# Closing each attention half one step earlier, and moving the rounding work beside it

## The edit

The close of a half moves from step 10 to step 9 of the half, and with it `den_hi` (8 to 7) and `den_lo` (9 to 8). The rounding of the `m` parts on ScalarE moves from steps 6, 12, 20 to 3, 11, 19, and their remainders on GpSimd from 8, 17, 22 to 6, 14, 22. The rounding of value parts on ScalarE moves from 19, 22 to 17, 21, and their remainders on GpSimd from 20, 23 to 18, 23. No instruction is added or removed. The close of the last half (`TD_LAST`) stays.

```diff
-TD = 10
+TD = 9
 TD_LAST = 6
...
-M_HI_AT = {6: (0, 2), 12: (1, 0), 20: (1, 1)}
-M_AT = {8: (0, 2), 17: (1, 0), 22: (1, 1)}
+M_HI_AT = {3: (0, 2), 11: (1, 0), 19: (1, 1)}
+M_AT = {6: (0, 2), 14: (1, 0), 22: (1, 1)}
...
-NAT_HI_AT = {19: (0, 1), 22: (2,)}
-NAT_LO_AT = {20: (0, 1), 23: (2,)}
+NAT_HI_AT = {17: (0, 1), 21: (2,)}
+NAT_LO_AT = {18: (0, 1), 23: (2,)}
```

## The computation

```python
x = _layernorm(x + attn(x))                       # 16 heads of 16
x = _layernorm(x + xattn(x, ctx))                 # the bulk of the work, below
x = _layernorm(x + ffn(x))                        # 256 -> 1024 -> 256, gelu
# xattn: x (16, 56, 256), ctx (16, 1500, 128), 16 heads of 128
q = rmsnorm((x @ Wq).reshape(B, Sq, H, D), gq)
k = rmsnorm((ctx @ Wk).reshape(B, Skv, H, D), gk)
v = (ctx @ Wv).reshape(B, Skv, H, D)
attn = softmax(einsum('bqhd,bkhd->bhqk', q, k) / sqrt(D))
out = einsum('bhqk,bkhd->bqhd', attn, v).reshape(B, Sq, H * D) @ Wo
```

## Where the time went without the edit

| | before |
|---|---|
| median of 3 runs | 1287.86 us |
| the profiled execution | 1287.56 us, span 1285.8 us |
| PE busy | 1245.1 us (97%) |
| DVE busy | 1144.4 us (89%) |
| POOL busy | 1062.7 us (83%) |
| ACT busy | 973.5 us (76%) |
| in the window 600 to 675 us: PE, DVE, POOL, ACT busy | 74.20, 73.06, 72.03, 63.79 us |
| one phase in mid-kernel (first Newton step on POOL, 603.65 to 667.55 us) | 63.9 us |
| chain that ended last | POOL 58%, PE 18%, issue 17%, DVE 5% |

### Its profile

One profiled execution on the slowest core, in us unless ns is written; L12 is line 12 of the kernel. 1 busy time (PEld: TensorE's weight loads), 2 busy tenths in 40 slices (PEclk: granted clock), 3 DMA queues, 4 the chain that ended last, 5 costly groups with the idle time before them and its releaser, 6 DMA issues.

```text
span 1285.8 us, 24031 instructions
## 1 busy us (share of the span) xinstructions
PE 1245.1 (97%) x6024; PEld 956.8 (74%) x6024; DVE 1144.4 (89%) x4434; ACT 973.5 (76%) x4019; POOL 1062.7 (83%) x937
## 2 busy tenths in 40 slices
PE   8889999999999999999999999999999999999998
PEld 5767657677777777777777777777777777778787
DVE  5865679999999999999999999999999999986755
ACT  2667887888888888888888888888888888853442
POOL 5744462899999999999999999999999999998730
PEclk9999999999999999999999999999999999999999
DMA  7050140101010101010101110111111111030300
GB/s 261 35 201 1 58 181 23 57 23 52 23 50 25 50 25 49 25 49 26 49 27 47 29 45 29 45 29 45 30 45 29 45 29 45 1 114 2 142 1 29
DMA packets 34106, 66.55 MB, mean 52 GB/s; under 512 B 3056, under 2 KB 22640, under 8 KB 32176
## 3 DMA queue, kind: packets, MB, share of 16 engines
q1 hardware_dynamic: 32976, 64.66, 15.0%
q10 hardware_dynamic: 992, 0.36, 0.1%
HBM read 56.89 MB, written 8.13 MB: 51 GB/s over the span
## 4 chain that ended last, share of the span: by engine, by line
POOL 58%; PE 18%; issue 17%; DVE 5%; ACT 1%; DMA 1%; POOLq 0%; DVEq 0%; ACTq 0%
POOL xa_den L1225 24%; POOL probs_r L1239 10%; POOL xa_scores L1214 7%; POOL xa_ctx_m L1175 3%; PE om_ps L1597 3%; POOL xa_den L1232 3%; POOL xa_q_lo L1149 3%; POOL ctxT_lo L1155 2%; PE xq_ps L636 2%; POOL xa_nat_r L1245 2%; PE xa_o_ps L1590 1%; POOL xa_den_lo L1199 1%; POOL xa_lg L1165 1%; PE sa_ps L407 1%; PE xq_ps L615 1%
## 5 line engine op out<-in xcount | busy, mean ns | idle before, releaser
L1323 ACT ACTIVATE xa_k_ps<-xa_k_ps 125x128 f32<-125x128 f32 x1536 | 400.4, 261 | 75.4 <-PE xa_k_ps L1498 73.3
L1388 DVE CUSTOM_DVE_ANT_0 xa_k_ps<-xa_k_ps,xa_ctx_m 125x128 f32<-125x128 f32 x1536 | 397.1, 318 | 16.0 <-PE xa_k_ps L1508 15.7
L1323 ACT ACTIVATION_READ_ACCUMULATOR xa_k_ps<-xa_k_ps 125x1 f32 x1536 | 284.5, 185 | 0.0
L1225 POOL TENSOR_TENSOR xa_den<-probs,xa_den 125x896 f32<-125x896 f32 x128 | 271.2, 2119 | 3.3 <-ACT probs L1306 3.1
L1306 ACT ACTIVATE probs<-xa_scores 125x896 f32<-125x896 f32 x192 | 182.3, 950 | 106.4 <-issue 70.2
L1424 DVE TENSOR_TENSOR xa_scores<-xa_s_ps,xa_rk 125x448 f32<-125x448 f32 x384 | 235.8, 614 | 15.6 <-PE xa_s_ps L1498 15.6
L1507 PE MATMUL xa_k_ps<-wk_parts,xa_ctxT_hi 128*125 128x512 f32 x384 | 206.9, 539 | 13.4 <-ACT xa_k_ps L1323 11.1
L1388 DVE DVE_READ_ACCUMULATOR2_ANT xa_ss<- 125x1 f32 x1536 | 210.7, 137 | 0.0
L1239 POOL TENSOR_TENSOR probs_r<-probs,xa_p_hi 125x896 fp32r<-125x896 f32 (+1 forms) x96 | 198.4, 2067 | 0.6
L1399 DVE TENSOR_TENSOR xa_max_ps<-xa_scores,xa_max_ps 125x448 f32<-125x448 f32 x320 | 196.5, 614 | 0.0
L1590 PE MATMUL xa_o_ps<-probs,xa_ctx_nat 125*128 125x448 f32 x396 | 181.5, 539 | 0.0
(11 more groups left out here) (193 smaller groups left out, 2614.1 us busy)
## 6 DMA issues: line engine op xcount, KB each, us to landing
xa_ctx_m<-in_ctx SPq DMA_DIRECT2D x48, 250.0 KB
xa_ctx_nat<-in_ctx SPq DMA_DIRECT2D x16, 750.0 KB
ctxT_in<-in_ctxT SPq DMA_DIRECT2D x84, 125.0 KB, 2.1
qo<-in_xo_w SPq DMA_DIRECT2D x1, 2048.0 KB, 15.6
qo<-in_xq_w SPq DMA_DIRECT2D x1, 2048.0 KB, 15.7
vo_scratch<-qo SPq DMA_DIRECT2D x2, 1024.0 KB, 4.0
w_parts_scratch<-ws_hi SPq DMA_DIRECT2D x2, 1024.0 KB, 5.9
w_parts_scratch<-ws_lo SPq DMA_DIRECT2D x2, 1024.0 KB, 7.4
```

The costliest lines, as they stand in the source:

```text
L1225: pool.tensor_tensor(den2[:, :, :], probs_pair(y), so_far, ALU.add).then_inc(den_done, 1)
L1323: last = act.activation(cols, cols, ACT.Square, scale=MEAN ** 0.5, accum_out=ss[:, j // 2, head:head + 1])
L1388: form = dve.tensor_tensor_reduce(cols, cols, ctx_m[:, j // 2, :], 2 * MEAN, 0.0, ALU.mult, ALU.add, ss[:, j // 2, head:head + 1])
```

## A guess before measuring

The prediction took GpSimd, busy 72.03 of 75 us, to bound the kernel mid-kernel. Removing its wait before den_lo gave 4 to 5 us, with 0 to 1 us lost: 1287.9 less 4, about 1284 us, range 1276 to 1292.

## Timing with the edit

New time over old: 1.0125, so slower.

| | before | after |
|---|---|---|
| median | 1287.96 us (1287.56 to 1288.26) | 1303.98 us (1303.68 to 1304.5) |
| ratio, 95% interval | | 1.0125 [1.0107, 1.0143] |
| span of the profiled execution | 1285.8 us | 1302.7 us |
| one phase on POOL, first Newton step to the next but one | 603.65 to 667.55: 63.90 us | 612.93 to 678.02: 65.09 us |
| POOL, DVE, ACT busy in that phase | 61.16, 61.96, 53.78 us | 61.10, 62.37, 53.66 us |

A forecast was written before the change was run, and what follows sets the result against it.

The forecast's parts named there:

- a loop with ScalarE through the score shift of step 10 and ctxT_hi: Mid-kernel, ScalarE waits 1.66 us for GpSimd's shift, then makes ctxT_hi, for which GpSimd waits 23.9 us in 25 waits.
- this loop should stay as it is: GpSimd-ScalarE loop: nothing ahead of step 10's score shift on GpSimd is taken away, so no change was expected there.
- the squares of step 9 would end some 2 us later: On ScalarE, Ln and Exp (0.55 and 0.58 us) before two exponentials, waiting for the denominator's matmul, delay the squares 2 us.
- a stall of TensorE at step 11: TensorE stands about 1.4 us at step 11, counted as moved from step 1, losing 0 to 1 us of the gain.
- The strongest way to the other side: TensorE's step 11 stall isn't absorbed: a quarter microsecond in each of 30 halves, 7.5 us, about 1295 us; slower had chance 0.23.
- The gain of 4 us: GpSimd's 0.33 us wait before den_lo vanishes as den_hi comes earlier; over about 15 phases, 4 to 5 us.
- mere moves: On GpSimd, den_lo, the m remainders and the value remainders only change places before the step 10 shift; no cost given.

## Review

### Why the prediction was wrong

**The main cause.** The kernel is slower by 16 us because ScalarE became late in the first half of each phase, where it had no slack. The loop is this: GpSimd shifts a pair of score tiles by their maximum, ScalarE takes their exponentials and, further down its queue, makes ctxT_hi, the rounded part of the next context tiles, and GpSimd waits for ctxT_hi to form the remainder, ctxT_lo. GpSimd's wait for ctxT_hi before step 12 grew from 1.30 to 2.91 us a phase, while its work stayed at 61.1 us. Two pieces do it. The close of a half (the sum and reciprocal of the softmax denominator) at step 9 puts Ln, and a 1.53 us wait for the denominator's matmul, in front of two exponentials that could have run meanwhile; with the close alone moved the kernel took 1296.5 us, and with the same move but Ln and Exp behind those exponentials on ScalarE 1287.98 us, as before. And the 0.6 us rounding of an m part (a piece of the context that VectorE multiplies with) at step 11 stands in front of the exponential on which ctxT_hi waits; moved alone from 12 to 11 it took the kernel before from 1288.16 to 1293.64 us, with the wait up from 1.30 to 1.81 us. The close alone raised that wait by 1.07 us, and in the changed kernel the rounding put back to step 12 lowered it by 0.54 us, which together are the 1.61 us. In time that last step gave back only 2 us (1302.11 us), as GpSimd's wait in the second half rose from 0.61 to 0.94 us: there ScalarE began its exponential 0.41 us after the shift instead of 0.08. How the 16 us divide over the entries stays open.

**What held.** The prediction began with GpSimd, busy 72.03 of 75 us, in a loop with ScalarE through the score shift of step 10 and ctxT_hi. After the change GpSimd's named waits are 3.52 us a phase where they were 2.28, 1.24 us more in a phase that grew by 1.19, and in the nine kernels whose traces are read the phase less these waits is 61.5 to 61.7 us, while the phase goes from 63.90 to 65.26 us. Any queue with constant work and no other wait would give such a sum, so it needs the other engines beside it, and their named waits don't follow the time. Between 300 and 1100 us TensorE's matmuls waited 25.5 us for ScalarE after the change (1303.98 us) and 2.9 us with the value tables put back (1303.76 us), its weight loads 51.4 and 43.6 us, and GpSimd's waits for ctxT_hi were 42.7 us in both. VectorE's waits were 21.1 us before (1287.96 us) and 21.0 us with the rounding put back to step 12 (1302.11 us). Busy times don't settle it, as TensorE's, whose ends are modelled, is 63.12 of 63.90 us in the phase before. By the Trainium skill, page "Perfetto Trace Analysis", section "Identifying the Most-Contended Engine", one would look for the engine with the highest occupancy. In this trace VectorE (61.96 of 63.90 us) stands above GpSimd (61.16), so occupancy alone doesn't name the queue whose waits made the difference.

**The step that failed: "this loop should stay as it is".** It followed from GpSimd's side only, that nothing ahead of the shift was added or removed there. The slack of ScalarE was read in the second half, where it stood 1.66 us waiting for GpSimd's shift of the scores. There GpSimd makes a 1.3 us m remainder between its addition to the denominator and the shift. The first half has none, and in the trace of before ScalarE began that exponential at 657.37 us, right behind the shift's end at 657.28: slack about 0.1 us. The prediction itself said that the squares of step 9 would end some 2 us later, which in the first half had to make that exponential late; with the close alone moved it began 1.2 us after the shift's end, and the wait for ctxT_hi rose from 1.30 to 2.37 us. In the trace after the change ScalarE ran Ln at 661.03 us, Exp at 661.61 and only then the first exponential, at 662.09, its order in the program. By the Trainium skill, page "PSUM — Partial Sum Buffer", section "Engine vs sequencer instructions", ScalarE's queue is strictly first in, first out, and this trace agrees.

**The delay was priced at the wrong engine.** The prediction looked for it as a stall of TensorE at step 11, 1.4 us, and counted it as moved there from step 1, where TensorE stood 0.74 us for ScalarE already. After the change TensorE's matmuls stood only 0.39 us there, in the second half, and none at step 1. Their longest stall, 1.70 us a phase, lay elsewhere, behind ScalarE's wait for the value part, and it did not set the time: with the value tables put back it was gone and the kernel took 1303.76 us. What counted was ctxT_hi, further down the same ScalarE queue, which the prediction didn't follow. The strongest way to the other side, "the stall isn't absorbed", was near in kind and sized at 7.5 us against the 16 measured.

**The gain of 4 us wasn't there.** The prediction took 0.33 us a phase off, GpSimd's wait before den_lo, the remainder of the denominator. That wait did vanish. Yet with the close moved and ScalarE's order mended, where nothing else was lost, the kernel took 1287.98 us against 1288.16: GpSimd's 0.33 us before den_lo turned into 0.38 us more before ctxT_lo. By that kernel's trace the denominator's matmul, a step earlier, stood 0.47 us for VectorE on TensorE's queue, the projection behind it came 0.48 us later, and ScalarE waited for it before it could reach its exponential. That this wait holds the gain back is read from the trace; no run removes it. The wait taken off GpSimd would have been worth its length only if the engines that feed it had come earlier by as much.

**Two entries were counted as mere moves.** The rounding at step 11 was not named. The second of the two value parts rounded at step 17 needs the buffer that the product of step 18 frees, and ScalarE's queue runs ahead into a wait of 2.6 us. What the moved value tables cost depends on the rest: nothing in the whole change (1303.76 us with them put back, against 1303.98), 4.4 us with the close moved and the m tables as before (1300.92 against 1296.5), and 20 us on the kernel before (1308.26), because there den_hi, the rounded denominator, comes late to GpSimd, which stands 1.36 us for it. The parts don't add up: the close alone costs 8 us, the values alone 20, both tables together 21, and all together 16.

### What to carry to other kernels

Before moving a piece that waits on another engine, list what stands behind it in the same queue and measure the slack of each half or stage by itself, from the end of what it waits for to its start; a slack read in one half doesn't hold for the other. If a piece must go a step earlier, put it behind the work that is already ready: here that order was worth 8 us. Here the costs of such moves didn't add (8, 20 and 21 us for parts of a change that cost 16), so each entry is to be timed with the others as they will be.

### What the runs showed that was not expected

A rounding of 0.6 us, placed one step earlier in a queue that is idle for 16% of the phase (ScalarE, 53.78 of 63.90 us busy), cost 5.5 us in all. And closing a step earlier, a loss of 8 us by itself, made up for 5 us of what the tables cost: 1309.34 us with the close at step 10, 1303.98 with it at step 9.
